# Row maxima of the attention scores: split in two bf16 parts before the transpose, one bf16 transpose and one transfer

## What was changed

`split_max`, new on VectorE at the last step of the slot, writes the maxima in bf16 and then their rest in bf16 into `max_parts` (its other 64 columns are zeroed once), in place of the subtract that VectorE did from PSUM after the transpose. TensorE transposes all of it by one bf16 transpose against a bf16 identity, ScalarE copies 64 rows of 128 bf16 out of PSUM, and one transfer in place of two writes both rows of the query stack.

```diff
--- before.py
+++ after.py
@@ -142,6 +142,8 @@
         bv_wide = sb("bv_wide", [P, P])
         bias_out = sb("bias_out", [P, D])
         ident = sb("ident", [P, P])
+        ident_half = sb("ident_half", [P, P], BF16)
+        max_parts = sb("max_parts", [P, P // (MAX_PARTS * QT * H), MAX_PARTS, H, QT], BF16)
         q_steps = sb("q_steps", [P, P], BF16)
         k_steps = sb("k_steps", [P, P], BF16)
         zeros = sb("zeros", [P, S], BF16)
@@ -170,7 +172,7 @@
         w_high = sb("w_high", [P, E, D])
         parts = sb("parts", [P, 2, PARTS, S], BF16)
         rest = sb("rest", [P, 2, S])
-        mT = sb("mT", [H, MAX_PARTS, S], BF16)
+        mT = sb("mT", [MAX_PARTS * QT * H, P], BF16)
         logits = sb("logits", [P, QT, E])
         top = sb("top", [P, QT, 8])
         topi = sb("topi", [P, QT, 8], U32)
@@ -211,6 +213,7 @@
         act_stack, dve_stack, pool_fill, pool_zero, dve_zero, dve_weights, act_weights = sems(
             "act_stack", "dve_stack", "pool_fill", "pool_zero", "dve_zero", "dve_weights", "act_weights")
         dma_first = sem("dma_first")
+        act_ident = sem("act_ident")
         pool_steps, ld_zero = sems("pool_steps", "ld_zero")
         dma_x = sems(*(f"dma_x{b}" for b in range(NB)))
         dma_scratch_q, dma_scratch_k = sems("dma_scratch_q", "dma_scratch_k")
@@ -219,7 +222,7 @@
         dve_stats, dve_mv, pool_eps, pool_rstd, xn_done = sems("dve_stats", "dve_mv", "pool_eps", "pool_rstd", "xn_done")
         pe_xnT, act_xnT, dve_halves, act_high, pool_xb = sems("pe_xnT", "act_xnT", "dve_halves", "act_high", "pool_xb")
         pe_qk, act_part1, dve_rest, act_part2, part3_done = sems("pe_qk", "act_part1", "dve_rest", "act_part2", "part3_done")
-        pe_score, dve_max, pe_mT, act_mT, dve_mT = sems("pe_score", "dve_max", "pe_mT", "act_mT", "dve_mT")
+        pe_score, dve_max, pe_mT, act_mT, dve_split = sems("pe_score", "dve_max", "pe_mT", "act_mT", "dve_split")
         pe_vg, act_v, dve_top, dve_index, dve_hit, act_gate, dve_total, pool_gate = sems(
             "pe_vg", "act_v", "dve_top", "dve_index", "dve_hit", "act_gate", "dve_total", "pool_gate")
         pe_scoreT, act_exp, pe_pv, act_oT = sems("pe_scoreT", "act_exp", "pe_pv", "act_oT")
@@ -313,9 +316,9 @@
                 if has(s, -1):
                     m = t + (-1)
 
-                    sp.wait_ge(dve_mT, upto(m))
-                    for part in range(MAX_PARTS):
-                        sp.dma_start(qstack[m.buf][MAX_ROW + part:MAX_ROW + part + 1], mT[:, part]).then_inc(dma_max, 16)
+                    sp.wait_ge(act_mT, upto(m))
+                    sp.dma_start(qstack[m.buf][MAX_ROW:MAX_ROW + MAX_PARTS].rearrange("r h (q t) -> r (h q) t", q=QT),
+                                 mT[:]).then_inc(dma_max, 16)
                 if s == 1:
                     load_stacks(Seq(0, PRE), slice(0, H), dma_stack[PRE])
                 if has(s, NB):
@@ -557,8 +560,8 @@
                         take_values(t, s)
                     if n == 1 and has(s, -1):
                         act.wait_ge(pe_mT, upto(mix))
-                        act.wait_ge(dma_max, upto(mix + (-1), per=MAX_PARTS, unit=16))
-                        a.copy(mT[:, 0], m0[0:H, 0:S]).then_inc(act_mT, 1)
+                        act.wait_ge(dma_max, upto(mix + (-1), unit=16))
+                        a.copy(mT[:], m0[0:MAX_PARTS * QT * H, 0:P // 2].bitcast(BF16)).then_inc(act_mT, 1)
                     if n == 2 and has(s, PRE):
                         part1(t + PRE)
                     if n == 6 and has(s, -2):
@@ -594,6 +597,8 @@
 
             act.wait_ge(pool_const, 2)
             a.activation(table_load[:], minus_half[:], ACT.Exp)
+            act.wait_ge(pool_const, 5)
+            a.copy(ident_half[:], ident[:]).then_inc(act_ident, 1)
             act.wait_ge(dve_weights, 1)
             a.copy(wqk_hl[:, 0], w_high[:, 0:2]).then_inc(act_weights, 1)
             for k in range(NXT):
@@ -625,6 +630,16 @@
                 v.tensor_reduce(o, score_ps[n % 2][:].rearrange("p (h k) -> p h k", h=w),
                                 axis=AX.X, op=ALU.max, negate=True).then_inc(dve_max, 1)
 
+            def split_max(t):
+
+                dve.wait_ge(dve_max, upto(t, per=ITEMS))
+                dve.wait_ge(pe_mT, upto(t + (-1)))
+                stand_alone(dve, dve_passed)
+                maxima = negmax[t.buf][:].rearrange("p q h -> p h q")
+                v.tensor_copy(max_parts[:, 0, 0], maxima).then_inc(dve_split, 1)
+                dve.wait_ge(dve_split, upto(t, per=2, k=1))
+                v.tensor_tensor(max_parts[:, 0, 1], maxima, max_parts[:, 0, 0], ALU.subtract).then_inc(dve_split, 1)
+
             def best_experts(t):
 
                 dve.wait_ge(act_v, upto(t))
@@ -723,9 +738,6 @@
                         take_max(t, n)
                     if n == 1 and has(s, NXT):
                         measure(t + NXT)
-                    if n == 1 and has(s, -1):
-                        dve.wait_ge(act_mT, upto(mix))
-                        v.tensor_tensor(mT[:, 1], m0[0:H, 0:S], mT[:, 0], ALU.subtract).then_inc(dve_mT, 1)
                     if n == 2 and has(s, NXT):
                         moments(t + NXT)
                     if n == 2 and has(s, 0):
@@ -766,6 +778,8 @@
                         lower_experts(mix, 1)
                     if n == 11 and has(s, NXT):
                         halve_input(t + NXT, s)
+                    if n == 11 and has(s, 0):
+                        split_max(t)
                     if n == 11 and has(s, -2):
                         dve.wait_ge(pe_y, upto(fin))
                         dve.wait_ge(pool_sum, upto(fin, per=RESULT))
@@ -795,6 +809,7 @@
                 fill_stack(kstack[b], k_steps)
 
             v.memset(bv_wide[:], 0.0).then_inc(dve_zero, 1)
+            v.memset(max_parts[:], 0.0).then_inc(dve_zero, 1)
             measure(Seq(0, 0))
             moments(Seq(0, 0))
             dve.wait_ge(ld_qk, 16 * NQK)
@@ -820,7 +835,7 @@
             first_part3(Seq(0, 1))
             halve_input(Seq(0, 2), -1)
             dve.wait_ge(ld_w, 16 * NW)
-            dve.wait_ge(dve_zero, 1)
+            dve.wait_ge(dve_zero, 2)
             v.tensor_scalar(bv_wide[:], bv_wide[:], bv_sb[:], None, ALU.add).then_inc(dve_const, 1)
             fill_stacks(1)
             dve.wait_ge(pe_bias, 1)
@@ -877,7 +892,7 @@
                 else:
                     pe.wait_ge(act_exp, upto(f + (-1), per=ITEMS, k=ITEMS + n - 1))
                 if n == 0:
-                    pe.wait_ge(dma_max, upto(f, per=MAX_PARTS, unit=16))
+                    pe.wait_ge(dma_max, upto(f, unit=16))
                 ps = scoreT_ps[n % 2][:]
                 qs, ks = qstack[f.buf], kstack[f.buf]
                 if j < 2:
@@ -954,13 +969,13 @@
                                             start=True, stop=True)
                         ins.then_inc(pe_vg, 1)
                     if n == 1 and has(s, -1):
-                        pe.wait_ge(dve_max, upto(mix, per=ITEMS))
+                        pe.wait_ge(dve_split, upto(mix, per=2))
                         if s == 1:
                             pe.wait_ge(dve_bias, 1)
+                            pe.wait_ge(act_ident, 1)
                         pe.wait_ge(dve_out, upto(fin + (-1)))
-                        for q in range(QT):
-                            ins = tn.transpose(m0[0:H, q * P:(q + 1) * P], negmax[mix.buf][:, q], ident[:])
-                        ins.then_inc(pe_mT, 1)
+                        tn.transpose(m0[:, 0:P // 2].bitcast(BF16), max_parts[:].rearrange("p z a h q -> p (z a h q)"),
+                                     ident_half[:]).then_inc(pe_mT, 1)
                     if n == 1 and has(s, PRE):
                         pe.wait_ge(act_upper, upto(fin, per=2))
                         project(pre)
@@ -987,7 +1002,7 @@
                     if n == 8 and has(s, -2):
                         pe.wait_ge(act_oT, upto(fin))
                         if has(s, -1):
-                            pe.wait_ge(dve_mT, upto(mix))
+                            pe.wait_ge(act_mT, upto(mix))
                         else:
                             pe.wait_ge(dve_out, upto(fin + (-1)))
                         for q in range(QT):
```

## The computation

```python
xn = _layernorm(x)                                     # x: (32, 256, 128)
scores = einsum('bhqd,bhkd->bhqk', q, k) / sqrt(8)     # 16 heads, causal
attn = softmax(where(causal, scores, -inf))
attention = einsum('bhqk,bhkd->bhqd', attn, v) @ Wo.T + bo
top_val, top_idx = top_k(xn @ gate_w.T, 2)             # 8 experts
experts = sum(softmax(top_val) * (xn @ We)[top_idx])
out = x + attention + experts
```

## Baseline

| | before |
|---|---|
| median of 3 runs | 514.58 us |
| the profiled execution, span | 510.5 us |
| TensorE busy | 477.8 us (94%) |
| VectorE busy | 420.7 us (82%) |
| ScalarE busy | 396.9 us (78%) |
| GpSimd busy | 345.9 us (68%) |
| 300 to 400 us: TensorE, VectorE, ScalarE, GpSimd busy | 100.00, 87.63, 83.34, 74.17 us |
| granted TensorE clock, mean | 0.998 of full |
| chain that ended last | TensorE 89%, VectorE 3%, ScalarE 3%, DMA 2% |

### One profiled run, no edit

One profiled execution on the slowest core, in us unless ns is written; L12 is line 12 of the kernel. 1 busy time (PEld: TensorE's weight loads), 2 busy tenths in 40 slices (PEclk: granted clock), 3 DMA queues, 4 the chain that ended last, 5 costly groups with the idle time before them and its releaser, 6 DMA issues.

```text
span 510.5 us, 17312 instructions
## 1 busy us (share of the span) xinstructions
PE 477.8 (94%) x6274; PEld 393.8 (77%) x6274; DVE 420.7 (82%) x1111; ACT 396.9 (78%) x1062; POOL 345.9 (68%) x561
## 2 busy tenths in 40 slices
PE   2548799999999999999999999999999999999995
PEld 1437688888888888888888888888888888888863
DVE  5897698888888898888888898888888898888721
ACT  3644688888888888888888888888888888887773
POOL 7264657777777777778777777777777777755443
PEclk9999999999999999999999999999999999999999
DMA  4664746656547566655465566655556566552000
GB/s 124 195 140 117 188 122 152 161 136 156 134 119 162 130 151 156 160 139 145 105 168 128 148 154 160 156 141 143 139 128 147 138 152 161 133 132 44 15 13 22
DMA packets 64281, 67.79 MB, mean 133 GB/s; under 512 B 6828, under 2 KB 59180, under 8 KB 59484
## 3 DMA queue, kind: packets, MB, share of 16 engines
q1 hardware_dynamic: 64196, 66.68, 53.0%
HBM read 44.90 MB, written 21.23 MB: 130 GB/s over the span
## 4 chain that ended last, share of the span: by engine, by line
PE 89%; DVE 3%; ACT 3%; DMA 2%; issue 2%; SPq 0%; POOL 0%; DVEq 0%; POOLq 0%; ACTq 0%
PE m L841 23%; PE oT_ps L911 17%; PE scoreT_ps L887 13%; PE score_ps L867 12%; PE scoreT_ps L892 5%; PE score_ps L861 5%; PE m L953 3%; PE m L996 3%; PE m L1014 3%; PE m L926 2%; PE m L1021 1%; PE m L962 1%; DMA qstack<-mT 1%; ACT probs L499 1%; DVE negmax L625 1%
## 5 line engine op out<-in xcount | busy, mean ns | idle before, releaser
L625 DVE TENSOR_REDUCE negmax<-score_ps 128x2 f32<-128x512 f32 (+1 forms) x384 | 249.7, 678 | 46.4 <-PE score_ps L867 43.7
L499 ACT ACTIVATE probs<-scoreT_ps 128x512 f32<-128x512 f32 x384 | 216.5, 603 | 74.2 <-PE scoreT_ps L887 48.0
L394 POOL TENSOR_TENSOR fours<-lower,upper 128x512 f32<-128x512 f32 x64 | 81.7, 1276 | 54.1 <-ACT upper L549 54.1
L841 PE MATMUL m<-we_hl,xnT_hl 128*128 128x512 f32 x384 | 114.6, 420 | 0.0
L867 PE MATMUL score_ps<-kstack,qstack 72*128 72x128 bf16 (+1 forms) x1024 | 103.8, 224 | 5.6 <-DVE negmax L625 5.5
L887 PE MATMUL scoreT_ps<-qstack,kstack 123*128 123x128 bf16 (+1 forms) x1024 | 102.0, 221 | 3.3 <-DMA qstack<-mT 2.6
L911 PE MATMUL oT_ps<-probs,vaug 128*32 128x256 f32 (+1 forms) x2048 | 96.7, 329 | 0.2 <-ACT probs L499 0.2
L887 PEld LDWEIGHTS scoreT_ps<-qstack,kstack 123*128 123x128 bf16 (+1 forms) x1024 | 68.1, 98 | 26.5 <-ACT probs L499 15.4
L911 PEld LDWEIGHTS oT_ps<-probs,vaug 128*32 128x32 f32 x2048 | 57.3, 109 | 29.1 <-ACT probs L499 0.4
L549 ACT ACTIVATE upper<-m,weight 128x128 f32<-128x128 f32 x256 | 73.1, 376 | 8.2 <-PE m L841 8.2
L867 PEld LDWEIGHTS score_ps<-kstack,qstack 72*128 72x128 bf16 (+1 forms) x1024 | 72.1, 100 | 8.8 <-DVE negmax L625 7.6
(11 more groups left out here) (81 smaller groups left out, 649.7 us busy)
## 6 DMA issues: line engine op xcount, KB each, us to landing
kstack<-scratch SPq DMA_DIRECT2D x93, 192.0 KB
scratch<-parts SPq DMA_DIRECT2D x64, 192.0 KB, 2.4
qstack<-scratch SPq DMA_DIRECT2D x62, 192.0 KB
qstack<-scratch SPq DMA_DIRECT2D x31, 256.0 KB
x_sb<-in_x SPq DMA_DIRECT2D x32, 128.0 KB, 2.3
scratch<-parts SPq DMA_DIRECT2D x32, 128.0 KB, 1.9
out<-out_sb SPq DMA_DIRECT2D x32, 128.0 KB, 3.7
qstack<-mT SPq DMA_DIRECT2D x64, 8.0 KB, 2.1
```

The lines of the kernel that those rows point to most:

```text
L394: g.tensor_tensor(fours[:, :, q, :], lower[:, :, q, :], upper[:, :, q, :], ALU.add).then_inc(pool_sum, 1)
L499: a.activation(o, i, ACT.Exp, scale=SCALE).then_inc(act_exp, 1)
L625: v.tensor_reduce(o, score_ps[n % 2][:].rearrange("p (h k) -> p h k", h=w), axis=AX.X, op=ALU.max, negate=True).then_inc(dve_max, 1)
L841: ins = tn.matmul(o, l, r, start=first, stop=l is low)
```

## On the chip

The kernel needs nearly the same time, 0.43% less.

The change made the kernel 0.43% faster: 512.46 us median against 514.26 us, 20 runs each, ratio 0.9957 with a 95% interval of 0.9942 to 0.9973. By the ratio that is 2.2 us, between 1.4 and 3.0; the two medians differ by 1.8. Timed twice more beside the kernel before, the ratio was 0.9923 (0.9898 to 0.9947) and 0.9937 (0.9911 to 0.9964), which is 4.0 and 3.3 us.

The account below looks back on a forecast made before the run. TensorE was taken to bound the kernel from the sixth of 40 slices to the last but one. The terms, 4.7 + 0.7 - 1 - 0.3, about 4 us less, gave a forecast of 510.3 us, range 507.5 to 514.5.

Parts of the forecast that it names:

- TensorE bounds the kernel: From the sixth of 40 slices to the last but one, TensorE is busy 90% or more; only what leaves its queue saves time.
- The two fp32 transposes: On TensorE, one bf16 transpose of 0.06 to 0.08 us replaces 0.22 us per sequence, saving 4.5 to 5 us in all.
- The split: VectorE's split ahead of the output add takes 0.3 to 0.4 us; barely fits, charged likely 0.03 us per sequence, 1 us.
- The wait for the transfer of the maxima: Score matmuls' single 2.6 us wait, in the second slot, loses the subtract and one issue, giving back 0.5 to 1 us.
- A memset and a cast more at the start: At the kernel's start, an added memset and cast cost 0.3 us.
- What ScalarE, VectorE and SyncE save in the steady part: In the steady part, smaller casts and shorter waits of these engines give nothing by themselves.
- The strongest way to slower: Split takes 0.7 us, TensorE stands 0.3 us per transpose: 9.6 us lost, near 519.5 us; slower by over 1%: chance 0.08.

## Afterwards

### Why the prediction was right in direction and too high in size

Forecast were 510.3 us, about 4 us less than the 514.58 us that were then on record for the kernel before, in a range of 507.5 to 514.5; measured were 512.46 us, 2.2 us less than the kernel before by the ratio (1.4 to 3.0). (The forecast's terms add up to 4.1 us, which gives 510.5 and not quite 510.3.) A slot is the time from the first value-and-gate matmul of one sequence to that of the next, read from the traces. The main cause of the outcome: TensorE, which sets the time of a slot, lost 0.16 us of transposes in every slot, and got more than half of it back as waiting, because VectorE's new split makes the output add late and TensorE's waits for it, and for the projection behind it, are then passed one after another while nothing is left to cover them. A slot went from 14.407 to 14.367 us, a saving of 0.040 us; with the split on VectorE left out it took 14.280 us, so the late add costs 0.087 us in each slot. With the transpose moved behind the projection it took 14.240 us: another 0.040 us are lost because the short transpose stands directly ahead of the projection.

- *TensorE bounds the kernel, and what leaves its queue leaves the time.* Right. With the transpose moved behind the projection, all work kept, a slot took 14.240 us and the kernel was faster than before by a ratio of 0.9904 (0.9871 to 0.9938).
- *The two fp32 transposes take 0.22 us, one bf16 transpose 0.06 to 0.08, so 0.14 to 0.16 us go per sequence, 4.5 to 5 us in all.* The costs were right (0.22 and 0.06 us in the chain), and the whole of it came, 0.167 us, only with the transpose behind the projection. At its place in the change, directly ahead of the projection with its fp32 weights, only 0.127 us came even with the split left out and VectorE in time, as the projection took 0.76 us there and not 0.71. Over 32 sequences that is 4.1 us in place of 4.7, a small miss.
- *The split takes 0.3 to 0.4 us and makes the output add end that much later, just in time; 0 to 0.1 us per sequence, likely 0.03, 1 us in all.* This is the step that failed in size. The add did come about 0.3 us later and did end 0.16 us ahead of the transpose's weight load, so the transpose never waited. But the wait for the add stands ahead of two waits of the projection in one queue, and they passed 0.11 to 0.125 us apart; the projection's first weight load came 0.083 us behind the start of the transpose instead of 0.002. That is 0.087 us a slot, about 2.8 us over 32, where 1 us was charged: inside the 0 to 0.1 us allowed, but three times the 0.03 us taken, and by another way than the one looked at, which was whether the add ends in time for the transpose. With the same split added to the kernel before, the median slot stayed at 14.407 us: the two long transposes covered the very same waits.
- *The wait for the transfer of the maxima, once near the start, gets shorter by 0.5 to 1 us.* Not seen. That wait, which ends at about 62.8 us in the third slot and not in the second, was 2.6, 3.6 and 4.1 us in three profiles of the kernel before and 3.5, 3.9 and 2.7 us in three of the changed one. In its place the single transfer seems to take away rare waits later on: 0.3 or 0.6 us in three of five executions with two transfers, none in five with one. Timed, the changed kernel with two transfers was 1.3 us slower than with one, with intervals that overlap, so this is likely and not shown.
- *A memset and a cast more at the start cost 0.3 us.* Not told apart. The first value-and-gate matmul came at 21.9 to 22.3 us in three profiles of the kernel before and at 22.5 to 23.3 us in three of the changed one, but at 22.9 us too in the kernel before with the split added, which has neither.
- *What ScalarE, VectorE and SyncE save in the steady part is worth nothing by itself.* Nothing speaks against it: with the split added to the kernel before, VectorE was busy 430.3 us in place of 420.7, and the median slot stayed at 14.407 us.
- *The strongest way to slower, a split of 0.7 us with TensorE standing 0.3 us at every transpose.* It did not come; the two instructions took 0.17 and 0.19 us and the add followed within 0.31 us of the split's start.

The sum by what was measured: 4.1 us from the transposes less 2.8 us from the late add is 1.3 us, which is the 0.040 us of a slot times 32. The other 0.9 us of the 2.2 us measured is open, and in the two repeats, where the gain was 4.0 and 3.3 us, 2.7 and 2.0 us are. The kernel before alone had medians of 514.26, 516.32, 515.39 and 516.58 us in its four sets, so what is open is of the size by which these sets differ. It isn't in the profiled starts, where the sixth slot began at 99.8 to 102.0 us before and at 101.3 to 101.8 us after, nor is it TensorE's granted clock alone, as the runs of either kernel at a mean clock of 0.996 or more are still 2.4 us apart; the single transfer may be part of it. Leaving out the split gained 7.2 us where its slots explain about 4, and that surplus is open too. The split put behind the output add, which would leave the add on time, was not tried.

### What to carry to other kernels

When an instruction on the bounding engine is made shorter, count what it was covering: the waits queued behind it and the weight load of its successor, and not only its own time. A wait that is satisfied late delays every wait behind it in the queue, even when the instruction that it guards is in time; so put an instruction with a late input behind one whose inputs are early, and next to instructions of its own type. Where the start of a program varies by more than the change is worth, compare the steady slots of two traces and leave the spans alone, and look at the clock that each execution was granted near its start.

### What the runs showed of the hardware that had not been expected

Instructions of TensorE's queue that only wait, with all that they ask for there, still passed 0.111 to 0.125 us apart behind the late add, never less than 0.105 us in any trace, and the weight load behind the last came 0.076 us after it. And six matmuls with fp32 weights took 0.76 us behind a single bf16 transpose, against 0.71 us behind fp32 matmuls. The clock granted near the start went with the time of the whole run: at a mean of 0.996 or more the kernel before took 512.72 to 514.43 us, below that 514.89 to 518.66.
